# Three accumulator banks in one common order for the scores and the maximum's addition

**Profiler page.** How to read it: one execution, slowest core, us unless ns; L and a number is a source line. 1 busy time by engine, 2 the same in 40 slices (tenths; PEclk the granted TensorE clock), 3 DMA queues, 4 the chain that set the end, 5 groups by cost and what they waited for, 6 DMA issues and landing times.

```text
span 492.6 us, 7568 instructions
## 1 busy us (share of the span) xinstructions
PE 409.6 (83%) x2880; PEld 279.6 (57%) x2880; DVE 312.4 (63%) x443; ACT 172.5 (35%) x294; POOL 148.3 (30%) x156
## 2 busy tenths in 40 slices
PE   0479697958570898989888899998899999999995
PEld 0344243724230655555555555556688888888884
DVE  5989768989870845555666658536745444454445
ACT  1400000354221345455565554233444244243231
POOL 3926457274335001112122216114223033032010
PEclk9999889876796579888999999899999999999999
DMA  7802530004553461000000000111013013021002
GB/s 252 292 12 57 109 71 9 0 0 65 85 112 92 92 93 55 1 1 1 1 1 2 1 1 19 59 37 39 0 39 111 3 39 111 0 75 37 0 0 85
DMA packets 15836, 25.39 MB, mean 52 GB/s; under 512 B 2776, under 2 KB 9152, under 8 KB 15680
## 3 DMA queue, kind: packets, MB, share of 16 engines
q1 hardware_dynamic: 13760, 23.42, 19.1%
q10 hardware_dynamic: 2048, 1.58, 1.0%
HBM read 17.56 MB, written 1.15 MB: 38 GB/s over the span
## 4 chain that ended last, share of the span: by engine, by line
PE 63%; DVE 21%; ACT 5%; DMA 4%; SPq 3%; issue 2%; POOL 1%; DVEq 0%
PE PS L1119 13%; PE PS L1103 7%; PE PS L1206 6%; PE PS L1207 6%; PE PS L1208 6%; DVE XN L646 5%; ACT KVP L378 3%; PE PS L1222 3%; PE PS L1224 3%; PE PS L1223 3%; PE PS L1078 3%; PE PS L997 2%; PE PS L999 2%; PE PS L998 2%; DVE bst L629 2%
## 5 line engine op out<-in xcount | busy, mean ns | idle before, releaser
L828 DVE TENSOR_REDUCE negm<-PS 128x4 f32<-128x1024 f32 x64 | 77.0, 1218 | 66.1 <-PE PS L1078 65.3
L378 ACT ACTIVATE KVP<-PS 128x512 f32<-128x512 f32 x128 | 71.3, 597 | 73.1 <-PE PS L1103 71.0
L596 POOL TENSOR_TENSOR KS<-C,QS 128x768 fp32r<-128x768 f32 x17 | 31.4, 1848 | 120.0 <-ACT QS L425 120.0
L1103 PE MATMUL PS<-Q,KS 30*128 30x256 f32 x256 | 51.0, 346 | 12.0 <-ACT KVP L378 12.0
L1078 PE MATMUL PS<-KS,QS 30*128 30x256 f32 x256 | 43.6, 344 | 15.3 <-DMA QS<-LO 12.5
L1206 PE MATMUL PS<-HI,QS 128*128 128x512 f32 x136 | 53.5, 393 | 0.0
L1207 PE MATMUL PS<-LO,QS 128*128 128x512 f32 x136 | 53.3, 392 | 0.0
L1208 PE MATMUL PS<-HI,KS 128*128 128x512 f32 x136 | 52.9, 389 | 0.0
L911 DVE TENSOR_TENSOR KVP<-KVP,PS 128x512 f32<-128x512 f32 x34 | 23.3, 686 | 46.1 <-PE PS L1208 45.4
L1103 PEld LDWEIGHTS PS<-Q,KS 30*128 30x128 f32 x256 | 31.0, 197 | 35.4 <-ACT KVP L378 19.0
L438 ACT ACTIVATE QS<-osb 128x512 fp32r<-128x512 f32 x34 | 21.5, 632 | 84.4 <-DVE osb L914 84.4
(11 more groups left out here) (174 smaller groups left out, 749.5 us busy)
## 6 DMA issues: line engine op xcount, KB each, us to landing
C<-wpack_in SPq DMA_DIRECT2D x17, 448.0 KB, 3.2
KS<-KVP SPq DMA_DIRECT2D x48, 64.0 KB
T<-kpad_in SPq DMA_DIRECT2D x16, 128.0 KB, 5.2
QS<-HI SPq DMA_DIRECT2D x32, 64.0 KB
X<-x_in SPq DMA_DIRECT2D x2, 512.0 KB, 5.4
VA<-ctxT_in SPq DMA_DIRECT2D x1, 1024.0 KB, 8.5
CT<-ctxT_in SPq DMA_DIRECT2D x1, 1024.0 KB, 13.7
C<-ctx_in ACTq DMA_DIRECT2D x1, 1024.0 KB, 15.5
```

The source lines that it names most:

```text
L378: act.activation(PR[i], PS[:, 4 + i % 2, :], ACT.Exp).then_inc(S["p_done"], 1)
L828: dve.tensor_reduce(negm[:, o % 2, p // 2, g:g + 2, :], banks(g, 2).rearrange("p (g h s) -> p g h s", g=2, h=2), AX.X, ALU.max, negate=Tru ...
L1103: last = mm(PS[:, 4 + i % 2, k * L:(k + 1) * L], KS[j][rows, a0 + a, b2, k * 128:(k + 1) * 128], Q2[rows, o % 2, a, :], start=True, stop=True)
```

**Old kernel.**

| What | Before |
|---|---|
| median of 3 runs | 498.95 us (498.83 to 509.11) |
| the profiled execution | 494.46 us, span 492.6 us |
| busy in the span: PE, DVE, ACT, POOL | 83%, 63%, 35%, 30% |
| exponentials (L378) | 128, from 167.5 to 322.8 us, 597 ns each |
| PE busy, 240 to 260 us | 18.20 of 20 us, granted clock 1.00 |
| PE busy, 200 to 220 us | 18.33 of 20 us, granted clock 0.83 |

**Reference program.**

```python
q = jnp.einsum('oc,bct->bot', Wq, target) + bq[None, :, None]
k = jnp.einsum('oc,bcs->bos', Wk, source) + bk[None, :, None]
v = jnp.einsum('oc,bcs->bos', Wv, source) + bv[None, :, None]
q = q.reshape(b, HEADS, HEAD_DIM, t)
k = k.reshape(b, HEADS, HEAD_DIM, s)
v = v.reshape(b, HEADS, HEAD_DIM, s)
dot = jnp.einsum('bhdt,bhds->bhts', q, k) / math.sqrt(HEAD_DIM)
mask = target_mask[:, :, :, None] * source_mask[:, :, None, :]
dot = mask * dot - (1.0 - mask) * NEG
amap = jax.nn.softmax(dot, axis=-1) * mask
out = jnp.einsum('bhts,bhds->bhdt', amap, v)
```

**Patch.** Every octet makes nine uses of a common ring of the banks 4, 5 and 7: scores 0 to 5, the maximum's addition of the next octet, scores 6 and 7, which is the order in which TensorE issues them. A use waits until what the use three before it left in the bank has been read: by the exponential if it was a score, by the copy to `Q2` if it was an addition. The order on every engine stays as it was.

```diff
@@ -176,6 +176,15 @@
         def head_of(a, g):
             return 4 * g + a
 
+        def use_of_max(o):
+            return 9 * o - 2 if o else 0
+
+        def use_of_score(o, i):
+            return 9 * o + 1 + i + i // 6
+
+        def turn_bank(use):
+            return (4, 5, 7)[use % 3]
+
         def places(o):
             return o // 4, (o // 2) % 2, 2 * (o % 2)
 
@@ -375,13 +384,13 @@
                 act.wait_ge(S["e_ps"], 8 * o + i + 1)
                 if i % 4 == 0:
                     need(act, "pv_done", 2 * (o - 1) + i // 4 + 1)
-                act.activation(PR[i], PS[:, 4 + i % 2, :], ACT.Exp).then_inc(S["p_done"], 1)
+                act.activation(PR[i], PS[:, turn_bank(use_of_score(o, i)), :], ACT.Exp).then_inc(S["p_done"], 1)
 
             def take_q2(o):
 
                 act.wait_ge(S["aux_ps"], o + 1)
                 need(act, "e_ps", 8 * (o - 1))
-                act.activation(Q2[:, o % 2, :, :].rearrange("p a l -> p (a l)"), PS[:, 7, :], ACT.Copy).then_inc(S["q2_done"], 1)
+                act.activation(Q2[:, o % 2, :, :].rearrange("p a l -> p (a l)"), PS[:, turn_bank(use_of_max(o)), :], ACT.Copy).then_inc(S["q2_done"], 1)
 
             def take_ov(b):
 
@@ -1079,16 +1088,27 @@
                                   KS[j][rows, a, b2, :], start=True, stop=True)
                 last.then_inc(S["s_ps"], 1)
 
+            def bank_free(use):
+
+                octet, at = (use - 3 - 1) // 9, (use - 3 - 1) % 9
+                if use < 3:
+                    pe.wait_ge(S["q_done"], 4)
+                elif use == 3 or at == 6:
+                    pe.wait_ge(S["q2_done"], octet + 2)
+                else:
+                    pe.wait_ge(S["p_done"], 8 * octet + at + (1 if at < 6 else 0))
+
             def add_max(o):
 
                 j, b2, a0 = places(o)
+                bank = turn_bank(use_of_max(o))
                 pe.wait_ge(S["nm_done"], 2 * o + 2)
-                need(pe, "q2_done", o)
-                mm(PS[:, 7, :], identr[:, :], QS[j][:, a0:a0 + 2, b2, :], start=True, stop=False, skip_group_check=True)
+                bank_free(use_of_max(o))
+                mm(PS[:, bank, :], identr[:, :], QS[j][:, a0:a0 + 2, b2, :], start=True, stop=False, skip_group_check=True)
                 for a in range(2):
                     for half in range(2):
                         c = a * L + half * 128
-                        last = mm(PS[:, 7, c:c + 128], NM[:, o % 2, a, half, :], identr[:, :], start=False, stop=(a + half == 2), skip_group_check=True)
+                        last = mm(PS[:, bank, c:c + 128], NM[:, o % 2, a, half, :], identr[:, :], start=False, stop=(a + half == 2), skip_group_check=True)
                 last.then_inc(S["aux_ps"], 1)
 
             def score(o, i):
@@ -1097,10 +1117,11 @@
                 a, g = i // 4, i % 4
                 if i == 0:
                     pe.wait_ge(S["q2_done"], o + 1)
-                need(pe, "p_done", 8 * o + i - 1)
+                bank = turn_bank(use_of_score(o, i))
+                bank_free(use_of_score(o, i))
                 rows = slice(32 * g, 32 * g + RQ)
                 for k in range(2):
-                    last = mm(PS[:, 4 + i % 2, k * L:(k + 1) * L], KS[j][rows, a0 + a, b2, k * 128:(k + 1) * 128],
+                    last = mm(PS[:, bank, k * L:(k + 1) * L], KS[j][rows, a0 + a, b2, k * 128:(k + 1) * 128],
                               Q2[rows, o % 2, a, :], start=True, stop=True)
                 last.then_inc(S["e_ps"], 1)
```

**Outcome.** Faster: a run takes 4.6% less time than it did.

| What | Before | After |
|---|---|---|
| median, all runs of the comparison | 500.79 us (498.83 to 509.11, 4 runs) | 482.75 us (476.34 to 487.69, 4 runs) |
| ratio, with its 95% interval | | 0.9543 (0.9436 to 0.9651) |
| span of the profiled execution | 492.6 us | 474.5 us |
| one octet at full clock | 8.70 us | 7.89 us |
| weighting blocks of over 3 us on the chain, from 180 us to the last VectorE chain | 4 | 0 |

The ratio is taken over executions that the chip left undisturbed, while medians and ranges hold all of them, so the two do not give the same distance: 18.0 us by the medians, about 23 us by the ratio.

The account below looks back on a forecast made before the run. Between 168 and 297 us TensorE was taken as the bound, its chain of waits broken twice per octet by an exponential. 26 places at 0.43 us make 11 us, from 498.95 to about 488 us, range 480 to 496.

Parts of the forecast that it names:

- A score no longer waits for the exponential two back, and meets it again one user later: In TensorE's octets, scores 1 and 5 stop waiting; score 2 and the maximum's addition wait instead, about 0.43 us gained each.
- 26 places at 0.43 us, 11 us: About 26 TensorE waits ahead of the last VectorE chain each give back 0.43 us, 11 us in all.
- Fewer gaps may take some low-clock blocks away: Four or five weighting blocks take 3.31 us instead of 1.86; fewer TensorE gaps may remove some, counted only in the range.
- Denser work makes the chip lower the clock oftener: On TensorE, ten more low-clock weighting blocks cost 14.5 us against 11 gained, 502 us; slower by over 2%: chance 0.03.

**Why the prediction was right in its mechanism and wrong in its size.**

The forecast was 488 us, 11 us less than before, all of it from waits, with the clock only in the range; the measured ratio was 0.9543 (0.9436 to 0.9651), about 23 us, and 18 us by the medians (500.79 to 482.75). By the ratio the 498.95 us of the forecast would have become 476, below its range of 480 to 496.

**The main cause of the outcome is the shorter octet:** 8.70 us before and 7.89 after at full clock, 10.5 us over the thirteen octets ahead of the last VectorE chain. The rest that the traces show is TensorE's clock, 6.2 us between the two profiles.

- *A score no longer waits for the exponential two back, and meets it again one user later.* Right to the row. Score 2 and the maximum's addition took over the waits, 0.43 and 0.54 us of idle time in the octet after the change. TensorE's idle time for exponentials did not shrink (12.0 us before, 13.1 after); the matmuls that used to follow the wait now run ahead of it, under the exponential.
- *26 places at 0.43 us, 11 us.* Right in the sum: 10.5 us in the profiles. The two places of an octet give unequal parts, 0.48 us at score 2 and 0.33 at the addition. With the old waits put back on the three banks an octet took 8.82 us; with only score 1's, 8.19; with only score 5's, 8.28. On one chip the kernel before with four matmuls added ahead of score 5, which ran its octets at full clock in the profile, and the changed kernel had spans of 484.3 and 473.8 us, again 10.5 us apart.
- *Fewer gaps may take some low-clock blocks away; the centre of the forecast left that out.* This is the step that failed. The forecast put this term at nothing in its sum. The trace of the kernel before had four blocks of 32 weighting matmuls that took 3.1 to 3.5 us instead of 1.86; after the change there were none. At 1.65 us each for three (an octet of 10.35 against 8.70) and 1.3 us for the fourth, their end measured 6.2 us, more than half of the forecast gain. They were allowed for in the range alone, although the change acts on the very place that they come from.
- *That place.* In the profiled executions the kernel before lost its long blocks when four matmuls were added ahead of score 5, and kept three when the same four were added ahead of score 1. The changed kernel got three back with only score 5's old wait, and had none with only score 1's. In every trace of this case that has such blocks ahead of the last VectorE chain (15 in five kernels) each is the weighting of heads 0 to 3, the first behind the maximum's addition. So they belong to the part of the octet with score 5 and the addition. It is not the idle time alone: 0.43 us of it stayed where the added matmuls kept the clock up. On another chip five of six executions with the matmuls ahead of score 5 took 495 to 503 us at mean clocks of 0.928 to 0.937, and no trace tells where their clock fell; so it is not shown that the added matmuls hold in every execution.
- *Denser work makes the chip lower the clock oftener.* The way to the slower side did not occur. With TensorE busy 20.00 of 20 us (the weighting split and score 7 moved forward) the granted clock was 1.00. With score 7 moved forward alone (busy 18.4 to 18.9 of 20 us) three long blocks came back, beside a gap of 0.54 us ahead of the addition that the changed kernel has too, without long blocks; neither the busy share nor that gap by itself tells when the clock falls.
- *What stays open.* 10.5 and 6.2 us, with 0.95 us at the start and 0.4 elsewhere, make the 18.1 us between the profiles. The timed executions of the kernel before lay higher still (498.83 us and above, against 494.46 us for the profiled one), and no trace of them was kept, so it is not shown that the last 5 us or so of the 23 are the clock's. On another chip its executions ran from 487.52 us at a mean clock of 0.940 to 500.19 at 0.917, while with four matmuls added ahead of scores 1 and 5 all four stayed at 485.65 to 487.08 us and 0.946 to 0.947; that fits a cost of 10 us and more by the clock, but the long executions were not traced. The spread of the changed kernel, 476 to 490 us on one chip, is explained in part: two of its profiles differ by 4.7 us behind the thirteen octets (32.03 and 27.32 us between the same two weighting blocks, granted clock 0.83 and 1.00 between 280 and 300 us). Halving the idle time of its remaining gaps with added matmuls left the spread as it was.

**What to carry to other kernels.**

Count a bank's wait by who has to wait next, not by the idle time: a third buffer left as much idle time as there was, and still took 0.8 us out of an octet of 8.7, because more work stood ahead of the wait. If the trace shows stretches at half clock, find out which place of the loop they follow, and price their end as a term of the sum if the change acts there. Before work is moved into a gap, see whether it costs anything where it stands: moving four small matmuls that ran beside others in the array into a gap left the octet at 7.89 us.

**What the runs showed of the hardware.**

The granted clock fell for single weighting blocks in a loop whose octets are all alike: 1.00 between 198.2 and 201.1 us, 0.55 between 201.1 and 204.5, near the lower of its two levels (1.2 and 2.4 GHz), and 32 matmuls took 3.31 us instead of 1.86. What TensorE did before the fall was the part with score 5, a gap of 0.46 us and the addition, busy 2.44 of 2.90 us. The changed kernel, which was less busy by the profile (17.2 of 20 us after the change, 18.2 before), had no such fall in these octets.

The Trainium skill, "TensorE: Matmul & The Clock Gate", section "A second HAM failure mode: psum-queue depth-cycling", tells of a kernel that cycles through banks and idles briefly between groups of matmuls, so that the clock swings between its two levels. The traces here agree in that the clock fell beside gaps as short as 0.45 us (in three of thirteen octets), but the gap is not the whole cause: in the profiles with four small matmuls more in the same part, and a gap of 0.43 us still there, it did not fall.

Matmuls of 30 rows beside others in other row groups cost no time of their own here: from the start of score 6 to the weighting it took 0.42 us with score 6 alone and 0.44 with the four matmuls of a maximum block beside it; four more in each of two maximum blocks left the octet at 7.85 and 7.94 us. The Trainium skill, "TensorE: Matmul & The Clock Gate", section "Part 3: Packing small matmuls — row/col tiling", says that matmuls at different tile positions run at once; these rows agree.
